# The closing product by 2^14 in the unpacking of gate and up weights, moved from VectorE to ScalarE

## The chip, the cores and the metric

One core of a Trainium2 chip runs the whole kernel. The metric is the device time of one execution in microseconds (us); of the kernel before, three executions are given, and one execution was taken with the hardware profiler.

Engines are written as in the profile: PE is TensorE (PEld its weight loads), DVE is VectorE, ACT is ScalarE, POOL is GpSimd, SP is SyncE, which issues most DMAs.

## The reference, cut to what matters

```
x = x + tanh(g_xattn) * xattn(ctx, ctx, layernorm(x), ssm_kernel, D, head_dim=8)   # 32 heads of 8 channels, 512 steps
x = x + tanh(g_ffn)   * ffn(layernorm(x), gate_up_packed, gate_up_scales, down_packed, down_scales)

# xattn, per head:   kv = k_i * v_j;  out = sum_i (causal_conv(kv, ssm_kernel) + kv * D) * q_i
# ffn:               w = FP4_LUT[nibble] * scale(group of 128 inputs)     (eight 4-bit codes in each int32)
#                    gate, up = x @ w_gu.T (split);  h = silu(gate) * up;  y = h @ w_down.T;  y / rms(y)
```

## The kernel before, in words

Sixteen batches of 256 channels and 512 steps are worked through as 32 heads of 8 channels; a head is a block of 128 rows. Each head goes through an attention part (a causal convolution as matmuls with a Toeplitz matrix of taps) and then, four heads at a time (a group), through the feed-forward part.

The order of every engine's work is written out by hand, as one in-order stream for each engine with semaphores between them. The streams have two stages.

**The opening** (about the first 104 us) does the attention of heads 0 to 3, in a loop over heads on PE and ACT, and written out line by line on DVE. For a head h the pieces that matter are these.
- ACT `take_q(h+1)` (L662, L663) copies the turned q rows out of PSUM; `pairs_high(h+1, 0)` and `(h+1, 1)` (L679) round the two halves of the products k*v to f16.
- POOL `pairs(h, n)` (L810, L812) makes those products, `pairs_low(h+1, n)` (L836) the f16 rest of each half; a few one-column operations (L842 to L862) stand between.
- PE `conv(h, n, b)` (L536) convolves quarter n of the head, and `conv(h, 0, 0)` waits for `pairs_low(h, 0)`. `gather(h, n)` (L513) sums a quarter's terms into y_sum; `turn_c`, `turn_q`, `turn_out`, `turn_x` (L482) are transposes. `turn_x(h-1)` waits for `take_q(h+1)`.
- DVE `weigh(h, n)` (L967, L970, L975) multiplies a convolved quarter with q into z, for which `gather(h, n)` waits. `x_low(h)` (L1010) waits for ACT `x_high(h)` (L693).
- ACT `take_sums(h, n)` (L733) copies a gathered quarter into o_cols.

**The ticks** follow: a table of numbered ticks (`TICKS`, `STEPS`) from which every engine takes its pieces in order. There is one gate/up step per tick: PE makes two matmuls (L557, L559), and ACT multiplies the partial sum in PSUM by a ratio of group scales (`rescale`, L711) before PE's next step on the same tile. Every eighth tick ends a pair of tiles: ACT `silu` (L701), DVE `make_h` (L1019), ACT `h_high` (L719), POOL `h_low` (L868).

**The unpacking of gate and up weights** is cut into six batches (`GATE_BATCHES`: five of 512 output columns, a last one of 256), each one pass of two functions on DVE. `gate_bits` (L1090 to L1096) separates the sizes and signs of the 4-bit codes with integer operations. `gate_values` (L1106, twice) shifts them so that each code becomes the bits of a small f16 number in `w_gu`, and then (L1112) multiplies the batch in place by 2^14 to bring the numbers to their values; that product posts `w_scaled`, for which PE waits at the first gate/up step on a batch's tiles. Batches 0 to 3 are unpacked in the opening, at about 21, 41, 64 and 77 us, and batches 4 and 5 at ticks 24 and 44 (bits) and two ticks later (values). The down weights are unpacked likewise on DVE (`down_bits` L1039 to L1050, `down_values` L1060 to L1080).

Of the kernel before, what the change touches and what calls it, by code (L numbers as in the profile page):

```python
# [31 lines left out]
ALU = mybir.AluOpType  # L32
ACT = mybir.ActivationFunctionType
# [4 lines left out]
P = 128  # L38
# [47 lines left out]
def place(tick, stage, *what):  # L86
    TICKS.setdefault(int(tick), []).append((stage,) + what)
# [3 lines left out]
for _at in range(GROUPS * IC):  # L91
    _tick = TILE_TICKS * (2 * _at + 1) + 1 + STEP_TICKS * (LB - 1)
# [49 lines left out]
GATE_BATCHES = [(0, 2), (2, 2), (4, 2), (6, 2), (8, 2), (10, 1)]  # L142
# [10 lines left out]
for _tick, _batch in GATE_AT.items():  # L153
    place(_tick, "gate_bits", _batch)
    place(_tick + 2, "gate_values", _batch)
DOWN_STEPS = 2 * len(DOWN_BATCHES) + 4


# [6 lines left out]
def wait(eng, sem, count):  # L165

    if not isinstance(count, int) or count > 0:
        eng.wait_ge(sem, count)


def flamingo_block(nc, x, ctx, x_columns, ctx_columns, g_xattn, g_ffn, taps, skip, gu_packed, gu_scales, dn_packed, dn_scales,
                   identity, out):
    with ExitStack() as es:
        def sb(name, shape, dt):
            return es.enter_context(nc.sbuf_tensor(name, shape, dt))
# [4 lines left out]
        def sem(name):  # L180
            return es.enter_context(nc.semaphore(name))
# [7 lines left out]
        w_gu = sb("w_gu", [P, LB, 2 * INNER], F16)  # L189
# [64 lines left out]
        def h_at(g, part, c, rows):  # L254

            if g % 2 == 0:
                return h_even[:, part, c, rows]
            return (odd_high, odd_low)[part][:, c, rows]
# [22 lines left out]
        def y_home(head):  # L281
# [23 lines left out]
        bits_done, w_scaled, scales_split, rows_stored = (  # L305
            sem("bits_done"), sem("w_scaled"), sem("scales_split"), sem("rows_stored"))
        step_ready, step_done, step_scaled = sem("step_ready"), sem("step_done"), sem("step_scaled")
        dn_spread, dn_scaled = sem("dn_spread"), sem("dn_scaled")

        c_peak, x_moments, c_clamped, x_aggr, c_pow, var_ready, c_recip = (  # L310
            sem("c_peak"), sem("x_moments"), sem("c_clamped"), sem("x_aggr"), sem("c_pow"), sem("var_ready"),
# [28 lines left out]
        def rows_of(tensor, head, half):  # L340
            return tensor[8 * half:8 * half + 8, head * HD:head * HD + HD, :].rearrange("b i l -> i b l")

        def load_x(eng, head):
            wait(eng, x1_ready, head - 3)
            for half in range(2):
                eng.dma_start(x_in[64 * half:64 * half + 64, head % 4, :],
                              rows_of(x, head, half)).then_inc(x_loaded[head % 4], 16)
# [128 lines left out]
        def _(pe):  # L476
# [91 lines left out]
            def down(head, c):  # L568
# [3 lines left out]
                if c == 0:  # L572
                    if head == 0:
                        pe.wait_ge(dn_scaled, DOWN_STEPS)
                        pe.wait_ge(o_ready, EARLY * LB)
# [71 lines left out]
        def _(act):  # L647
            def scale_rows(head):
                act.wait_ge(c_recip, head + 1)
                act.activation(c_in[:, head % 2, :], c_in[:, head % 2, :], ACT.Copy,  # L650
                               scale=small(head, CREC)).then_inc(c_rows_ready, 1)

            def make_q(head):
                wait(act, q_turned, head)
                act.wait_ge(q_affine, head + 1)
                act.activation(q_rows[:, :], x_in[:, head % 4, :], ACT.Identity, scale=small(head, QS),
                               bias=small(head, QB)).then_inc(q_rows_ready, 1)

            def extend(dst, bank, done, scale):

                src = bank[:, :].rearrange("p (g c) -> p g c", c=HALF)
                act.activation(dst[:, :, 0:HALF], src, ACT.Copy, scale=scale).then_inc(done, 1)  # L662
                act.activation(dst[:, :, HALF:EXT], src[:, :, 0:EXT - HALF], ACT.Copy, scale=scale).then_inc(done, 1)  # L663

            def take_c(head):
                wait(act, pairs_ready, head * 4)
                act.wait_ge(c_turned, head + 1)
                extend(c_cols, turn_a, c_cols_ready, 32.0)

            def take_q(head):  # L670
                wait(act, z_filled, (head - 1) * LB * 3)
                act.wait_ge(q_turned, head + 1)
                extend(q_cols[:, head % 2], turn_b, q_cols_ready, 1.0)

            def pairs_high(head, n):
                if n == 0:
                    wait(act, conv_done, (head - 1) * LB)
                act.wait_ge(pairs_ready, head * 4 + 2 * n + 2)
                act.activation(pair_hi[:, head % 2, 4 * n:4 * n + 4, :], pair32[:, 4 * n:4 * n + 4, :],  # L679
                               ACT.Copy).then_inc(pairs_hi, 1)  # L680
# [33 lines left out]
            def h_high(g, u):  # L714
                pair = g * IC + u
                if u == 0 and g >= 2:
                    act.wait_ge(y_done, (g - 1) * QUAD)
                act.wait_ge(h_ready, pair + 1)
                act.activation(h_at(g, 0, u, slice(0, ROWS)), silu_g[:, pair % 2, :],  # L719
                               ACT.Copy).then_inc(h_hi, 1)  # L720
# [8 lines left out]
            def take_sums(head, n):  # L729
                if n == 0:  # L730
                    wait(act, out_turned, head - 1)
                act.wait_ge(gathered, head * LB + n + 1)
                act.activation(o_cols[:, head % 2, n, :], y_sum[:, n * P:n * P + P], ACT.Copy).then_inc(o_ready, 1)  # L733

            load_x(act, 0)
            act.dma_start(ident[:, :], identity).then_inc(ident_in, 16)
            act.dma_start(gate_scales[:, :, :], gu_scales).then_inc(scales_in, 16)
# [15 lines left out]
            for head in range(OPEN):  # L753
                if head > 0:
                    scale_rows(head + 1)
                    take_sums(head - 1, 3)
                make_q(head + 1)
                take_c(head + 1)
                take_sums(head, 0)
                if head > 0:  # L760
                    normalise(head - 1)
                take_sums(head, 1)
                take_q(head + 1)
                pairs_high(head + 1, 0)
                if head > 0:
                    x_high(head - 1)
                pairs_high(head + 1, 1)
                take_sums(head, 2)
            take_sums(OPEN - 1, 3)
            for tick in range(FIRST_TICK, LAST_TICK):  # L770
                step = STEPS.get(tick)
                if step:
                    g, tile, k = step
                    if k < LB - 1:
                        rescale(g, tile, k)
                    elif tile % 2 == 0:
                        silu(g, tile // 2)
                for stage, *what in TICKS.get(tick, []):
                    if stage == "gather":
                        take_sums(*what)  # L780
                    elif stage == "scale_rows":
                        scale_rows(*what)
                    elif stage == "take_c":
                        take_c(*what)
                    elif stage == "make_q":
                        make_q(*what)
                    elif stage == "take_q":
                        take_q(*what)
                    elif stage == "high":
                        pairs_high(*what)  # L790
                    elif stage == "normalise":
                        normalise(*what)
                    elif stage == "x_high":
                        x_high(*what)
                    elif stage == "square_y":
                        square_y(*what)
                    elif stage == "h_high":
                        h_high(*what)


        @block.gpsimd
# [129 lines left out]
        def _(dve):  # L931
# [96 lines left out]
            bits = [0]  # L1028
# [70 lines left out]
            def gate_values(batch):  # L1099
                first, count = GATE_BATCHES[batch]  # L1100
                size = gate_size[:, 0:gate_words(batch)[1]]
                dve.wait_ge(bits_done, bits[0])
                half = count * P // 2
                for late in range(2):
                    start = first * P + late * half
                    dve.tensor_scalar(gate_words_out[:, :, start:start + half], size.rearrange("p (b j) -> p b j", b=LB),  # L1106
                                      1 if late else 9, -0x71FF7200, ALU.logical_shift_left,
                                      ALU.bitwise_and).then_inc(bits_done, 1)
                bits[0] += 2
                dve.wait_ge(bits_done, bits[0])  # L1110
                cols = slice(first * 2 * P, (first + count) * 2 * P)
                dve.tensor_scalar(w_gu[:, :, cols], w_gu[:, :, cols], 2.0 ** 14, None, ALU.mult).then_inc(w_scaled, 1)  # L1112

            def split_scales():

# [103 lines left out]

            weigh(2, 0)  # L1220
            gate_values(2)
            weigh(2, 1)
            add_attention(1)
# [103 lines left out]
```

## Time and profile before

| | us |
|---|---|
| median of 3 runs (lowest to highest) | 938.06 (936.42 to 938.78) |
| the profiled execution's own time | 938.59 |
| span of its instructions | 936.8 |
| granted TensorE clock, mean | 0.985 |

| engine | busy us (share of the span) |
|---|---|
| PE | 863.2 (92%) |
| DVE | 623.1 (67%) |
| ACT | 592.4 (63%) |
| POOL | 641.6 (68%) |

By the chain of work that ended last, followed back from the end, PE holds 74% of the span, DVE 11%, ACT 8%, issue 4%, POOL 2%. Over the 104 us from 216 to 320 us, PE is busy for 102.05 us; in the opening and in the first ticks, from 104 to 216 us, it is busy for less: 28.46 of 36 us from 104 to 140, 30.59 of 40 us from 140 to 180, 28.28 of 36 us from 180 to 216.

How to read the rows: a row of the timeline gives the start in us, the duration in us, engine, line, operation, what is written from what, its shape and count, and in brackets the idle time of the engine ahead of it with the work that ended it. Durations of one engine's neighbours overlap a little, so the time from one start to the next is what an instruction costs its engine.

### The profile page before, as it was taken

The numbers are of one execution on the slowest core, as the hardware profiler recorded it, in microseconds if no ns is written. First come the engines' busy times: TensorE is split into PE (matmuls) and PEld (weight loads), VectorE is DVE, ScalarE is ACT, GpSimd is POOL, SyncE is SP. The second block draws the span as 40 slices with busy tenths as digits, with TensorE's granted clock in tenths as the row PEclk, the third lists the DMA queues.
The fourth block names the chain that finished last, engine by engine and source line by source line (L and its number), as shares of the span: only waits on it lengthen the run. The fifth ranks groups of instructions, "written<-read, shape, count | busy, mean of one in ns | idle before, by whom it ended". The sixth has DMA issues, their size and how long they took to land.

```text
span 936.8 us, 14160 instructions
## 1 busy us (share of the span) xinstructions
PE 863.2 (92%) x4994; PEld 497.9 (53%) x4994; DVE 623.1 (67%) x1246; ACT 592.4 (63%) x964; POOL 641.6 (68%) x645
## 2 busy tenths in 40 slices
PE   2999677779999999999999999999999999999997
PEld 1889444445555555555555555555555555543443
DVE  6789889877666767677766767777677766511110
ACT  3335366766777776666776776767666766677740
POOL 6766544588888788878887888878887877212121
PEclk9999898999999999999999999999999999999999
DMA  5115010344434333433334442323443320000001
GB/s 160 65 44 113 27 35 14 78 81 81 92 72 84 79 68 81 86 90 88 92 90 92 92 84 69 86 62 78 92 90 87 90 70 12 12 12 13 21 15 42
DMA packets 80117, 64.14 MB, mean 68 GB/s; under 512 B 51312, under 2 KB 61168, under 8 KB 79920
## 3 DMA queue, kind: packets, MB, share of 16 engines
q1 hardware_dynamic: 79040, 61.06, 28.4%
q10 hardware_dynamic: 1008, 2.20, 0.7%
q8 instruction: 39, 0.64, 0.5%
q14 instruction: 30, 0.25, 0.1%
HBM read 54.71 MB, written 8.53 MB: 68 GB/s over the span
## 4 chain that ended last, share of the span: by engine, by line
PE 74%; DVE 11%; ACT 8%; issue 4%; POOL 2%; DMA 1%; SPq 0%; ACTq 0%; POOLq 0%; DVEq 0%
PE conv L536 19%; PE gate_up L557 13%; PE gate_up L559 12%; PE y_sum L587 7%; PE y_sum L586 7%; PE y_sum L585 7%; ACT gate_up L711 3%; ACT pair_hi L679 2%; PE y_sum L513 2%; PE turn_a L482 2%; DVE o_cols L986 2%; DVE z L967 2%; PE turn_b L482 1%; PE gate_up L536 1%; DVE z L970 1%
## 5 line engine op out<-in xcount | busy, mean ns | idle before, releaser
L711 ACT ACTIVATE gate_up<-gate_up,step_scale 128x512 f32<-128x512 f32 x528 | 342.6, 662 | 179.2 <-PE gate_up L559 176.5
L557 PE MATMUL gate_up<-xn_cols,w_gu 128*128 128x512 f16 x704 | 269.4, 383 | 17.5 <-ACT gate_up L711 13.6
L559 PE MATMUL gate_up<-xn_cols,w_gu 128*128 128x512 f16 x704 | 268.5, 381 | 0.0
L536 PE MATMUL conv<-pair_hi,t_in 128*128 128x288 f16 x1184 | 243.9, 290 | 24.5 <-DVE z L975 16.7
L536 PEld LDWEIGHTS conv<-pair_hi,t_in 128*128 128x128 f16 x1184 | 116.1, 99 | 109.3 <-DVE z L975 23.1
L986 DVE TENSOR_REDUCE o_cols<-z 128x128 f32<-128x1280 f32 x112 | 166.3, 1485 | 3.1 <-issue 0.3
L836 POOL TENSOR_TENSOR pair_lo<-pair,pair_hi 128x1152 f16<-128x1152 f32 x64 | 152.6, 2397 | 11.9 <-ACT pair_hi L679 11.8
L810 POOL TENSOR_TENSOR pair<-c_cols 128x1024 f32<-128x1024 f32 x64 | 144.7, 2260 | 18.2 <-ACT c_cols L663 15.1
L1019 DVE SCALAR_TENSOR_TENSOR silu_g<-gate_up,step_scale,silu_g 128x512 f32<-128x512 f32 x88 | 65.8, 747 | 122.8 <-PE gate_up L559 122.8
L967 DVE TENSOR_TENSOR z<-conv,q_cols 128x512 f32<-128x512 f32 x120 | 82.5, 688 | 79.6 <-PE conv L536 79.0
L536 PE MATMUL conv<-pair_lo,t_in 128*128 128x288 f16 x592 | 123.2, 290 | 0.0
L557 PEld LDWEIGHTS gate_up<-xn_cols,w_gu 128*128 128x128 f16 x704 | 69.1, 98 | 99.2 <-ACT gate_up L711 41.0
L559 PEld LDWEIGHTS gate_up<-xn_cols,w_gu 128*128 128x128 f16 x704 | 69.3, 98 | 49.1 <-issue 1.3
L868 POOL TENSOR_TENSOR h_odd<-silu_g,packed_gu 128x512 f16<-128x512 f32 x44 | 51.0, 1159 | 63.7 <-ACT packed_gu L719 63.3
L868 POOL TENSOR_TENSOR h_even<-silu_g,h_even 128x512 f16<-128x512 f32 x44 | 51.0, 1159 | 60.0 <-ACT h_even L719 59.5
L701 ACT ACTIVATE silu_g<-gate_up,step_scale 128x512 f32<-128x512 f32 x88 | 60.7, 690 | 46.9 <-PE gate_up L559 43.4
L679 ACT ACTIVATE pair_hi<-pair 128x1152 f16<-128x1152 f32 x64 | 74.2, 1162 | 2.3 <-POOL pair L812 2.3
L536 PEld LDWEIGHTS conv<-pair_lo,t_in 128*128 128x128 f16 x592 | 58.8, 99 | 15.7
L585 PE MATMUL y_sum<-w_dn,h_even 128*128 128x512 f16 x176 | 66.7, 379 | 0.0
L586 PE MATMUL y_sum<-w_dn,h_even 128*128 128x512 f16 x176 | 66.7, 379 | 0.0
L587 PE MATMUL y_sum<-w_dn,h_even 128*128 128x512 f16 x176 | 66.7, 379 | 0.0
L970 DVE TENSOR_TENSOR z<-conv,q_cols 128x384 f32<-128x384 f32 x120 | 65.8, 549 | 0.0
(145 smaller groups left out, 1232.6 us busy)
## 6 DMA issues: line engine op xcount, KB each, us to landing
c_cols<-ctx_columns SPq DMA_DIRECT2D x24, 384.0 KB, 4.5
q_cols<-x_columns SPq DMA_DIRECT2D x24, 384.0 KB, 5.7
c_in<-ctx SPq DMA_DIRECT2D x64, 128.0 KB
t_in<-toeplitz_taps SPq DMA_DIRECT2D x32, 256.0 KB, 5.9
out<-x SPq DMA_DIRECT2D x64, 128.0 KB
x_in<-x SPq DMA_DIRECT2D x62, 128.0 KB
col_factors<-factor_rows SPq DMA_DIRECT2D x12, 192.0 KB, 5.0
more_factors<-factor_rows SPq DMA_DIRECT2D x12, 192.0 KB, 4.5
```

What stands on the lines that cost most here:

```text
L536: mm = pe.matmul(conv_home(head, n)[:, half, 0:PAIRS], w, m[:, head % 2, 2 * b + half, :], start=(b == 0 and part == 0 and m is pair_hi), ...
L557: pe.matmul(bank, w, xn_cols[:, g % 2, 0, k, :], start=(k == 0), stop=False, skip_group_check=(k > 0))
L559: mm = pe.matmul(bank, w, xn_cols[:, g % 2, 1, k, :], start=False, stop=True, skip_group_check=(k > 0))
L585: pe.matmul(bank, h_at(g, 0, c, rows), w_dn[:, 0, c, :], start=(c == 0), stop=False)
L586: pe.matmul(bank, h_at(g, 0, c, rows), w_dn[:, 1, c, :], start=False, stop=False)
L587: mm = pe.matmul(bank, h_at(g, 1, c, rows), w_dn[:, 0, c, :], start=False, stop=(c == IC - 1))
L711: act.activation(bank, bank, ACT.Copy, scale=step_scale[:, k, up * IC + u:up * IC + u + 1]).then_inc(step_scaled, 1)
L810: pool.tensor_tensor(pair32[:, g, 0:4 * HALF].rearrange("p g (d c) -> p g d c", d=4), spread(first, 0, 4), spread(first, 8, 4), ALU.mult). ...
L836: pool.tensor_tensor(pair_lo[:, head % 2, g, :], pair32[:, g, :], pair_hi[:, head % 2, g, :], ALU.subtract).then_inc(pairs_lo, 1)
L868: pool.tensor_tensor(h_at(g, 1, u, rows), silu_g[:, pair % 2, :], h_at(g, 0, u, rows), ALU.subtract).then_inc(h_lo, 1)
L967: dve.tensor_tensor(spread(first[:, :, 0:HALF], 2 * (HALF + 8), 4), spread(y, HALF, 4), spread(ql, 0, 4), ALU.mult).then_inc(z_filled, 1)
L986: dve.tensor_reduce(o_cols[:, head % 2, n, :].rearrange("p (g c) -> p g c", g=2), z[:, n % 2].rearrange("p g (s c) w -> p g c s w", s=SLOT ...
```

## The change

The product by 2^14 is taken out of DVE's `gate_values`. The two shifts now post a new semaphore, `values_placed`, once each. A new function on ACT, `lift(batch)`, waits until both shifts of its batch are done and multiplies the batch in place by 2^14 as an activation Copy with a scale, and that posts `w_scaled`. In the opening, `lift(head)` stands between `take_sums(head, 1)` and `take_q(head + 1)`, one for each of heads 0 to 3; batches 4 and 5 get theirs at ticks 28 and 48, two ticks after their values, behind what ACT has at that tick already. The work done is the same, with six instructions moved.

```diff
 for _tick, _batch in GATE_AT.items():
     place(_tick, "gate_bits", _batch)
     place(_tick + 2, "gate_values", _batch)
+    place(_tick + 4, "lift", _batch)
...
+            def lift(batch):
+
+                first, count = GATE_BATCHES[batch]
+                act.wait_ge(values_placed, 2 * batch + 2)
+                cols = slice(first * 2 * P, (first + count) * 2 * P)
+                act.activation(w_gu[:, :, cols], w_gu[:, :, cols], ACT.Copy, scale=2.0 ** 14).then_inc(w_scaled, 1)
...
                 take_sums(head, 1)
+                lift(head)
                 take_q(head + 1)
                 pairs_high(head + 1, 0)
...
                     elif stage == "h_high":
                         h_high(*what)
+                    elif stage == "lift":
+                        lift(*what)
...
                     dve.tensor_scalar(gate_words_out[:, :, start:start + half], size.rearrange("p (b j) -> p b j", b=LB),
                                       1 if late else 9, -0x71FF7200, ALU.logical_shift_left,
-                                      ALU.bitwise_and).then_inc(bits_done, 1)
-                bits[0] += 2
-                dve.wait_ge(bits_done, bits[0])
-                cols = slice(first * 2 * P, (first + count) * 2 * P)
-                dve.tensor_scalar(w_gu[:, :, cols], w_gu[:, :, cols], 2.0 ** 14, None, ALU.mult).then_inc(w_scaled, 1)
+                                      ALU.bitwise_and).then_inc(values_placed, 1)
```

ACT's stream in head 1 of the opening, before, from `make_q(2)` to `x_high(0)` (y_sum to o_cols is `take_sums`, turn_b to q_cols is `take_q`):

```order
L656 ACTIVATE more_factors<-x_in,head_small 128x512
L662 ACTIVATE c_cols<-turn_a 128x8x64
L663 ACTIVATE c_cols<-turn_a 128x8x32
L733 ACTIVATE o_cols<-y_sum 128x128
L685 ACTIVATE xn_rows<-x,head_small 128x512
L733 ACTIVATE o_cols<-y_sum 128x128
L662 ACTIVATE q_cols<-turn_b 128x8x64
L663 ACTIVATE q_cols<-turn_b 128x8x32
L679 ACTIVATE pair_hi<-pair 128x1152
L693 ACTIVATE xn_cols<-turn_b 128x4x128
```

The same piece in the changed kernel, whose lines are numbered one higher up to there:

```order
L657 ACTIVATE more_factors<-x_in,head_small 128x512
L663 ACTIVATE c_cols<-turn_a 128x8x64
L664 ACTIVATE c_cols<-turn_a 128x8x32
L734 ACTIVATE o_cols<-y_sum 128x128
L686 ACTIVATE xn_rows<-x,head_small 128x512
L734 ACTIVATE o_cols<-y_sum 128x128
L741 ACTIVATE w_gu<-w_gu 128x4x512
L663 ACTIVATE q_cols<-turn_b 128x8x64
L664 ACTIVATE q_cols<-turn_b 128x8x32
L680 ACTIVATE pair_hi<-pair 128x1152
L694 ACTIVATE xn_cols<-turn_b 128x4x128
```

The product over 128x4x512 (L741) now stands ahead of `take_q(2)`, and with it ahead of `pairs_high(2, 0)` and `x_high(0)`.

ACT's stream in the ticks about batch 4, before, from the silu at tick 26 to `h_high` at tick 31:

```order
L701 ACTIVATE silu_g<-gate_up,step_scale 128x512
L711 ACTIVATE gate_up<-gate_up,step_scale 128x512 x2
L662 ACTIVATE q_cols<-turn_b 128x8x64
L663 ACTIVATE q_cols<-turn_b 128x8x32
L711 ACTIVATE gate_up<-gate_up,step_scale 128x512 x2
L719 ACTIVATE h_even<-silu_g 128x512
```

And in the changed kernel:

```order
L702 ACTIVATE silu_g<-gate_up,step_scale 128x512
L712 ACTIVATE gate_up<-gate_up,step_scale 128x512 x2
L663 ACTIVATE q_cols<-turn_b 128x8x64
L664 ACTIVATE q_cols<-turn_b 128x8x32
L741 ACTIVATE w_gu<-w_gu 128x4x512
L712 ACTIVATE gate_up<-gate_up,step_scale 128x512 x2
L720 ACTIVATE h_even<-silu_g 128x512
```

The product stands behind `take_q(6)` and ahead of the rescales of ticks 29 and 31.

## Rows read from the trace of the kernel before

**Rows 1.** Line 1112, the moved product: count, ns min/median/max, starts, shapes.
```profile
L1112 DVE TENSOR_SCALAR w_gu<-w_gu x6: 426/694/694, 21.8 to 176.8; 128x2048 f16<-128x2048 f16 x5, 128x1024 f16<-128x1024 f16 x1
```
**Rows 2.** ACT's groups by line and shape: count, busy us, mean ns of one, idle before.
```profile
L679 ACT ACTIVATE pair_hi<-pair 128x1152 f16<-128x1152 f32 x64 | 74.2, 1162 | 2.3 <-POOL pair L812 2.3
...
L719 ACT ACTIVATE h_even<-silu_g 128x512 f16<-128x512 f32 x44 | 27.5, 625 | 9.2 <-DVE silu_g L1019 9.1
```
**Rows 3.** Timeline of ACT in the opening (take_q(1), take_q(2), x_high(2)).
```profile
32.25 0.60 ACT L662 ACTIVATE q_cols<-turn_b 128x512 f32<-128x512 f32 x1 [0.16 <-PE turn_b L482]
...
53.39 0.60 ACT L662 ACTIVATE q_cols<-turn_b 128x512 f32<-128x512 f32 x1
...
92.04 0.60 ACT L693 ACTIVATE xn_cols<-turn_b 128x512 f16<-128x512 f32 x1 [0.45 <-PE turn_b L482]
```
**Rows 4.** Timeline of POOL in the opening (pairs_low (1,0), (2,0), (2,1), (3,0)).
```profile
34.25 2.38 POOL L836 TENSOR_TENSOR pair_lo<-pair,pair_hi 128x1152 f16<-128x1152 f32 x1 [2.33 <-ACT pair_hi L679]
...
55.39 2.38 POOL L836 TENSOR_TENSOR pair_lo<-pair,pair_hi 128x1152 f16<-128x1152 f32 x1 [2.98 <-ACT pair_hi L679]
...
59.54 2.38 POOL L836 TENSOR_TENSOR pair_lo<-pair,pair_hi 128x1152 f16<-128x1152 f32 x1
...
74.07 2.40 POOL L836 TENSOR_TENSOR pair_lo<-pair,pair_hi 128x1152 f16<-128x1152 f32 x1 [3.01 <-ACT pair_hi L679]
```
**Rows 5.** Timeline of PE in the opening (first matmuls of conv and gather).
```profile
37.14 0.41 PE L536 MATMUL conv<-pair_hi,t_in 128*128 128x288 f16 x2
...
44.25 3.14 PE L513 MATMUL y_sum<-z,ident 128*128 128x128 f32 x18 [1.98 <-DVE z L975]
...
50.64 2.21 PE L513 MATMUL y_sum<-z,ident 128*128 128x128 f32 x18
...
58.55 0.41 PE L536 MATMUL conv<-pair_hi,t_in 128*128 128x288 f16 x2
...
63.88 2.28 PE L513 MATMUL y_sum<-z,ident 128*128 128x128 f32 x18 [0.48 <-DVE z L975]
...
68.64 2.21 PE L513 MATMUL y_sum<-z,ident 128*128 128x128 f32 x18
...
76.61 0.41 PE L536 MATMUL conv<-pair_hi,t_in 128*128 128x288 f16 x2
```
**Rows 6.** Timeline of DVE in the opening.
```profile
37.00 2.34 DVE L1186 TENSOR_SCALAR step_scale<-gate_s 128x11 f32<-128x11 f32 x1
...
42.76 0.68 DVE L967 TENSOR_TENSOR z<-conv,q_cols 128x512 f32<-128x512 f32 x1
...
59.58 2.89 DVE L1096 TENSOR_TENSOR x<-x 128x512 int32<-128x512 int32 x1
...
93.69 0.68 DVE L1010 TENSOR_TENSOR xn_cols<-turn_b,xn_cols 128x512 f16<-128x512 f32 x1
...
99.21 2.36 DVE L1075 TENSOR_TENSOR w_dn<-h_even,h_odd 128x2048 f16<-128x2048 f16 x2
```
**Rows 7.** Busy time of PE by stretches: length, PE busy (count), granted clock, DMA share, GB/s.
```profile
44.25:48.90 4.65, 4.65 (x26) 0.63 0.14 46
```
**Rows 8.** Timeline of PE in the first ticks.
```profile
129.81 0.42 PE L536 MATMUL conv<-pair_hi,t_in 128*128 128x288 f16 x2 [1.82 <-DVE z L975]
...
153.05 1.08 PE L482 MATMUL turn_a<-ident,o_cols 128*128 128x128 f32 x4 [2.19 <-DVE o_cols L986]
```
**Rows 9.** Timeline of DVE about batches 4 and 5.
```profile
148.77 0.69 DVE L1112 TENSOR_SCALAR w_gu<-w_gu 128x2048 f16<-128x2048 f16 x1
149.38 0.74 DVE L1019 SCALAR_TENSOR_TENSOR silu_g<-gate_up,step_scale,silu_g 128x512 f32<-128x512 f32 x1
...
178.33 0.69 DVE L967 TENSOR_TENSOR z<-conv,q_cols 128x512 f32<-128x512 f32 x1 [1.13 <-PE conv L536]
```
**Rows 10.** Timeline of ACT about batch 4.
```profile
146.69 0.71 ACT L711 ACTIVATE gate_up<-gate_up,step_scale 128x512 f32<-128x512 f32 x1
...
155.08 0.69 ACT L701 ACTIVATE silu_g<-gate_up,step_scale 128x512 f32<-128x512 f32 x1 [3.17 <-PE gate_up L559]
```

More of the change, by code:

```diff
@@ L307, in flamingo_block @@
         step_ready, step_done, step_scaled = sem("step_ready"), sem("step_done"), sem("step_scaled")
-        dn_spread, dn_scaled = sem("dn_spread"), sem("dn_scaled")
+        dn_spread, dn_scaled, values_placed = sem("dn_spread"), sem("dn_scaled"), sem("values_placed")
         c_peak, x_moments, c_clamped, x_aggr, c_pow, var_ready, c_recip = (
```

## The prediction, made before the changed kernel ran

> **What bounds the kernel now.** I read the page and the stretches first: from 216 us on TensorE is busy nearly without a gap (102.05 of 104 us, in the section on the profile), and before that it is not. The six products start between 21.8 and 176.8 us [rows 1], so only that part can change, and whatever shift is left behind it is carried unchanged to the end. Next I read the groups of line 1112 and of ScalarE, for the two prices. Then I read the timelines of the four engines side by side in the opening, to see who sets each start of TensorE. It is not one engine. VectorE sets `gather(1, 0)`, where TensorE had idled 1.98 us [rows 5]; GpSimd's f16 rest sets `conv(3, 0)`, which starts at 76.61 [rows 5], 0.14 us behind the end of `pairs_low(3, 0)` at 74.07 + 2.40 = 76.47 [rows 4]; and at the end of the opening VectorE does, with its down weights until 99.21 + 2.36 = 101.57 [rows 6]. ScalarE is idle for most of that time, but what it does is short and waited for: `take_q`, then `pairs_high`, then GpSimd's `pairs_low`, then `conv` of the next head.
>
> **The prices.** VectorE gives up 694 ns in each of five batches and 426 ns in the last [rows 1]; the step from one start to the next is 149.38 - 148.77 = 0.61 us [rows 9], and about 0.1 us of it was the wait behind the shifts, so 0.7 us of the stream. The Copy on ScalarE over 2048 elements is not in the trace. The nearest rows, both with f16 written, are 625 ns for 512 elements and 1162 ns for 1152 [rows 2]: 0.839 ns for each element more, so 1162 + 896 x 0.839 = 1914 ns. A neighbour overlaps by 0.1 us, so it costs the stream 1.8 us, and the half batch (1024) 0.95 us. The ends: at best as fast as on VectorE, 0.69 us, at worst four times the 512 row, 2.5 us. I take 1.8, since the longer of the two rows lies nearest.
>
> The Trainium skill (ScalarE: Activation LUTs, Rules for kernel authors) speaks against the move: for a multiplication use VectorE, which is up to about three times faster in 16-bit types. Its formula in What ACT_TABLE_LOAD costs, 186 ns + 0.833 ns per element, would make the Copy 1.89 us, an estimate from that page; VectorE's 694 ns agrees with the ratio. By that rule alone the six products would cost 5 x 1.2 + 0.6 = 6.6 us more; but it counts engine time and not who waits.
>
> **The opening, head by head**, as TensorE's start against before.
>
> *Head 0.* The shifts end before 21.8 [rows 1], so `lift(0)` does not wait. `take_q(1)`, at 32.25 after 0.16 us of idle [rows 3], is 1.55 us late, and with it `pairs_high(1, 0)`. `pairs_low(1, 0)` ended at 34.25 + 2.38 = 36.63 [rows 4], now 38.2, and `conv(1, 0)`, at 37.14 [rows 5], starts 1.2 us late. Meanwhile VectorE's L1186 took 2.34 us from 37.00 on eleven columns [rows 6], until GpSimd's second half was done; it is now held only by the first half, until 38.2. The second half, later too, then blocks one operation of `gate_bits(1)` for some 2.4 us. The operations up to the end of the shifts are 2.7 us: 38.2 + 2.7 + 2.2 = 43.1, and without L1112 `weigh(1, 0)` follows at once, against 42.76 [rows 6]. So `gather(1, 0)` is **+0.3** late: most of the delay falls into a wait that was there.
>
> *Clock.* TensorE now idles 1.98 + 0.3 - 1.2 = 1.1 us ahead of `gather(1, 0)`, since `conv(1, 0)` and what follows came later. Before, the clock granted from 44.25 to 48.90 was 0.63 [rows 7], so mostly the lower level (1.2 of 2.4 GHz): from `gather(1, 0)` to `gather(1, 1)` it took 50.64 - 44.25 = 6.39 us, where the same work a head later took 68.64 - 63.88 = 4.76 [rows 5]. An idle of 1.82 us ahead of 129.81 was followed by matmuls of full speed (0.42 us) [rows 8], so I expect 1.1 us to keep the clock: -1.6, together **-1.3**.
>
> *Head 1.* `take_sums(1, 1)` is 1.3 us early, the lift takes 1.8: `take_q(2)`, at 53.39 [rows 3], is 0.5 late. `pairs_low(2, 0)` ends at 55.39 + 2.38 + 0.5 = 58.3 [rows 4] and `conv(2, 0)` starts within **-0.1** of its 58.55 [rows 5], because 0.6 us of slack was there. But VectorE gains: L1096 lasted 2.89 us from 59.58 [rows 6], the time of `pairs_low(2, 1)` from 59.54 to 61.92 [rows 4]. Now `gate_bits(2)` is held by the first half and runs through in the gap to the second. So `gather(2, 0)` waits for TensorE alone: before, TensorE's work from 58.55 on was done at 63.88 - 0.48 of idle = 63.40, so with the 0.1 it starts at 63.3 against 63.88 [rows 5]: **-0.6**.
>
> *Head 2.* The lift adds 1.8, and there is no slack ahead of `conv(3, 0)`: **+1.2**.
>
> *Head 3.* Again 1.8, now 3.0 us on ScalarE. `x_high(2)`, from 92.04 to 92.64 [rows 3], ends at 95.6; `x_low(2)` had begun at 93.69 [rows 6], 1.05 us after it could, so it is 1.95 late. The down weights behind it collide with GpSimd's two halves, which are late too, one block each (before, one and a half), for which I put 0.25. VectorE ends the opening **+2.2** late, and TensorE's first step of the ticks waits for it.
>
> **The ticks.** *Batch 4.* VectorE is the bound here: `make_h` at 149.38 stood right behind L1112 [rows 9], and its sum released TensorE at 153.05 after 2.19 us of idle [rows 8]. That is 0.7 us earlier. ScalarE comes to `lift(4)` at 146.7, where its next rescale stood [rows 10], and waits until the shifts are done at 148.75; the lift ends its share at 150.6, and two rescales and `h_high` (1.6 us) are queued behind it. TensorE's step at tick 32 is then 3.7 us late. Both fall into waits that were there: TensorE needed `make_h` and then the sum until 153.05, ScalarE had 3.17 us of idle ahead of the silu at 155.08 [rows 10]. So **-0.7**. *Batch 5.* `weigh` behind L1112 had 1.13 us of idle ahead of it at 178.33 [rows 9], so nothing is won; ScalarE is 1.9 us late for four steps, which end at TensorE's next wait for a sum: 0.
>
> **Sum.** +2.2 - 0.7 = +1.5 us. Against the profiled execution's own 938.59 that is 940.1; this execution lies 0.5 us above the median of the runs, 938.06, against which I predict **939.6**. A measurement of this kernel can tell about 0.3%, 2.8 us, from no change, so this is no change: below 935.2 is faster, above 940.9 slower.
>
> **The rivals.**
>
> *A, the lateness arrives whole (slower).* Each lift delays `take_q`, and nothing is given back: 1.2 for head 0, 1.8 less 0.6 of slack for head 1, 1.8 and 1.8, together 6.0, less 0.7 at batch 4: +5.3, so 943.4. For it: conv waits for `pairs_low` in heads 3 and 4 already. Against it: `gather(1, 0)` and `gather(2, 0)` waited for VectorE. It decides at `gather(1, 0)`: if the clock still drops there (1.6 us) and L1096 is still blocked, most of this stands. A Copy of 2.5 us would add to the same side. The skill's rule above is of this kind.
>
> *B, ScalarE's wait at tick 28 (slower).* ScalarE's in-order queue stands 2 us behind VectorE with the rescales behind it. If the catching up ahead of 155.08 fails, 1.9 us (the lift's own time and a little more) stays and the 0.7 is not won: 1.5 + 0.7 + 1.9 = +4.1, so 942.2. Against it: the idle of 3.17 us.
>
> *C, the lifts are hidden (faster).* If only VectorE's time counts, 0.7 at `gather(1, 0)`, 0.7 at batch 4 and the clock's 1.6 are won and the lifts lie in ScalarE's idle: -3.0, so 935.1. For it: ScalarE idles most of the opening. Against it: the zero slack at 76.61, and the queue order, which puts the lift ahead of `take_q`.
>
> That the product does not move is excluded by the order of the streams.
>
> **Chances and range.** My forecast 0.58 (no change 0.48, and by its unknown sizes, the Copy's 0.69 to 2.5 us over three heads and the order in which VectorE and GpSimd block each other, some 2.4 us a time, slower 0.08 and faster 0.02). A 0.20 (slower 0.18), B 0.10 (slower 0.09), C 0.12 (faster 0.09); their remainders, 0.06, are no change. So faster 0.11, no change 0.54, slower 0.35. The range reaches from 935.8, short of C's price, to 943.2, short of A's, which leaves out about half of each.
>
> **What would show it.** Six Copies of about 1.9 and 1.05 us on ScalarE; `conv(1, 0)` late by 1.2 us; full clock from `gather(1, 0)` on; `gather(2, 0)` about 0.6 early; `conv(3, 0)` about 1.2 late; the end of the last down weights at 101.57 + 2.2 = 103.8; ScalarE idle for 2 us ahead of `lift(4)`. A lower clock in a stretch of the opening where it was full, or another pairing of VectorE's and GpSimd's operations, would make the sum wrong by 1.6 to 2.4 us each.

## The result, and the profile after

| | before | after |
|---|---|---|
| median of 20 executions each (lowest to highest), us | 938.04 (936.01 to 939.41) | 941.44 (938.50 to 942.46) |
| ratio, 95% interval | | 1.0039 [1.0032, 1.0046] |
| profiled execution: own time, span, mean clock | 938.59, 936.8, 0.985 | 941.79, 939.3, 0.986 |

The change costs 3.4 us. That is slower, just beyond the 0.3% that a measurement tells, 1.8 us above the forecast of 939.6 and inside its range. One thing is needed to read the median: eight of the twenty executions of before lie from 936.0 to 936.7 and most others from 938.0 to 939.4, while eighteen of after lie from 940.9 to 942.5, so the median of before moves with how many executions fall in its lower group.

The page of after, its busy shares and the chain that ended last (shares of the span):

```profile
PE 863.0 (92%) x4994; PEld 496.1 (53%) x4994; DVE 620.5 (66%) x1240; ACT 601.3 (64%) x970; POOL 639.8 (68%) x645
...
PE 70%; ACT 10%; DVE 10%; POOL 4%; issue 4%; DMA 1%; ACTq 0%; POOLq 0%; DVEq 0%
```

TensorE's work is what it was (863.2 before). VectorE gives up 2.6 us, ScalarE takes on 8.9, and the chain has moved from TensorE (74%) to ScalarE and GpSimd (8 and 2% before, 10 and 4% now).

The moved product in ScalarE's groups (count, ns min/median/max, starts, shapes), against [rows 1]:

```profile
L741 ACT ACTIVATE w_gu<-w_gu x6: 1057/1902/1910, 32.0 to 178.3; 128x2048 f16<-128x2048 f16 x5, 128x1024 f16<-128x1024 f16 x1
```

ScalarE's timeline in the opening of after, the first three lifts with what stands behind them, against [rows 3]:

```profile
31.97 1.90 ACT L741 ACTIVATE w_gu<-w_gu 128x2048 f16<-128x2048 f16 x1
33.77 0.59 ACT L663 ACTIVATE q_cols<-turn_b 128x512 f32<-128x512 f32 x1
...
51.96 1.90 ACT L741 ACTIVATE w_gu<-w_gu 128x2048 f16<-128x2048 f16 x1
53.76 0.59 ACT L663 ACTIVATE q_cols<-turn_b 128x512 f32<-128x512 f32 x1
...
71.33 1.91 ACT L741 ACTIVATE w_gu<-w_gu 128x2048 f16<-128x2048 f16 x1
73.13 0.59 ACT L663 ACTIVATE q_cols<-turn_b 128x512 f32<-128x512 f32 x1
```

No lift waits for its shifts, and each holds `take_q` back. TensorE's timeline of the same stretch, the starts that the prediction walked by, against [rows 5]:

```profile
38.29 0.41 PE L537 MATMUL conv<-pair_hi,t_in 128*128 128x288 f16 x2 [0.99 <-POOL pair_lo L847]
...
44.77 2.29 PE L514 MATMUL y_sum<-z,ident 128*128 128x128 f32 x18 [1.36 <-DVE z L986]
...
49.54 2.21 PE L514 MATMUL y_sum<-z,ident 128*128 128x128 f32 x18
...
58.28 0.41 PE L537 MATMUL conv<-pair_hi,t_in 128*128 128x288 f16 x2 [0.67 <-POOL pair_lo L847]
...
62.97 2.21 PE L514 MATMUL y_sum<-z,ident 128*128 128x128 f32 x18
...
77.64 0.41 PE L537 MATMUL conv<-pair_hi,t_in 128*128 128x288 f16 x2 [0.89 <-POOL pair_lo L847]
```

Where before only `gather` waited in this stretch, for VectorE, each first `conv` of a head now waits for GpSimd's f16 rest. Pieces of the chain that ended last in after, from 51 to 95 us (start us, us, what), show why:

```profile
52.06 0.17 ACT w_gu L741
...
52.35 1.41 issue
53.76 0.59 ACT q_cols L663
...
71.44 1.80 ACT w_gu L741
73.24 0.48 ACT q_cols L663
74.00 1.06 ACT pair_hi L680
75.13 2.38 POOL pair_lo L847
77.64 0.90 PE conv L537 x6
...
90.80 1.80 ACT w_gu L741
```

The lifts of heads 2 and 3 stand on the chain, with 1.80 us each. That of head 1 stands on it too, though its time is mostly written as "issue": ScalarE was at that lift from 51.96 to 53.86 us, as its timeline above shows. Only that of head 0 does not. To stand on the chain of after is not yet to cost time against before: `conv(2, 0)`, behind the lift of head 1, starts at 58.28 against 58.55 [rows 5]. From lift to lift it is 90.80 - 71.44 = 19.36 us, and the first `conv` of heads 3 and 4 stand 97.01 - 77.64 = 19.37 us apart, against 94.90 - 76.61 = 18.29 before: a loop through ScalarE, GpSimd and TensorE, in which the lift lies.

The first gate step on TensorE, in after and in before:

```profile
113.78 0.38 PE L558 MATMUL gate_up<-xn_cols,w_gu 128*128 128x512 f16 x1
```

```profile
112.06 0.38 PE L557 MATMUL gate_up<-xn_cols,w_gu 128*128 128x512 f16 x1
```

It is 1.72 us late, the steps from 136 to 147 us 1.67, those from 162 to 173 us 1.53, and from 182 us on all are 2.6 late, to the end.

### The profile page after: what moved, and what is told of

It is laid out like the page before. It is cut to its first block, busy times and chain, and to the rows that moved or that the text cites. A ratio compares the mean times of both kernels' runs of the same rounds, so it can differ in the third digit from the quotient of the medians.

```text
span 939.3 us, 14160 instructions
## 1 busy us (share of the span) xinstructions
PE 863.0 (92%) x4994; PEld 496.1 (53%) x4994; DVE 620.5 (66%) x1240; ACT 601.3 (64%) x970; POOL 639.8 (68%) x645
## 4 chain that ended last, share of the span: by engine, by line
PE 70%; ACT 10%; DVE 10%; POOL 4%; issue 4%; DMA 1%; ACTq 0%; POOLq 0%; DVEq 0%
PE conv L537 17%; PE gate_up L558 13%; PE gate_up L560 12%; PE y_sum L587 7%; PE y_sum L588 7%; PE y_sum L586 7%; ACT gate_up L712 3%; ACT pair_hi L680 3%; POOL pair L821 2%; PE turn_a L483 2%; DVE o_cols L997 2%; DVE z L978 1%; PE turn_b L483 1%; DVE z L981 1%; PE gate_up L537 1%
```

## The experiments

Ratios are to the kernel before, run on the same chip beside each. Starts of TensorE are taken from the start of `gather(0, 0)`, at 25.32 in the first profile of before, where two profiles began differently; the first gate step stands 112.06 - 25.32 = 86.74 us behind it in before and 88.47 in after.

**The opening alone, and the ticks alone.** The first kernel lifts heads 0 to 3 on ScalarE and multiplies batches 4 and 5 on VectorE; the second does the reverse.

```diff
-    place(_tick + 4, "lift", _batch)
...
+                if batch >= OPEN:
+                    dve.wait_ge(values_placed, 2 * batch + 2)
+                    cols = slice(first * 2 * P, (first + count) * 2 * P)
+                    dve.tensor_scalar(w_gu[:, :, cols], w_gu[:, :, cols], 2.0 ** 14, None, ALU.mult).then_inc(w_scaled, 1)
```

> The four lifts of the opening stay on ScalarE ahead of take_q, the products of batches 4 and 5 go back to VectorE in the ticks. First theory: the lateness of take_q is all of the opening's loss, 2.1 us at the end of the opening in the traces, and the rest of the loss lies at batches 4 and 5. Then this runs at 1.0022 of the kernel before (+2.1 us). Rival: the loss of the whole, 3.4 us, is the opening's, and what the traces show at batch 5 is the chance of the granted clock: then 1.0036 (+3.4 us).

> The products of batches 0 to 3 are on VectorE as before, those of batches 4 and 5 on ScalarE at ticks 28 and 48. First theory: ScalarE's wait for VectorE at tick 28 eats the 0.7 us that VectorE wins, and the longer stretch of low clock behind batch 5 adds 1.1: together +0.9 us, 1.0010. Rival: only the opening loses, so 1.000 (within 0.3 us).

Measured: 942.29 against 938.19, 1.0038 [1.0026, 1.0051], for the opening alone; 937.52, 0.9993 [0.9984, 1.0001], for the ticks alone. The opening carries the whole loss. In the profile of the opening alone TensorE is 1.73 us late at the first gate step and 2.54 from 182 us on, step for step what after shows (1.72 and 2.6), although nothing is lifted in its ticks. So the microsecond that after loses between 173 and 182 us is not the price of `lift(5)`.

**The lift without the relief, and the relief without the lift.** One kernel leaves every product on VectorE and adds a Copy with a scale of 1 on ScalarE, in the place of the lifts of heads 0 to 3, for which TensorE waits. The other takes the product away from both engines.

```diff
+                act.activation(w_gu[:, :, cols], w_gu[:, :, cols], ACT.Copy, scale=1.0).then_inc(w_scaled, 1)
```

```diff
-                lift(head)
...
-                                      ALU.bitwise_and).then_inc(values_placed, 1)
+                                      ALU.bitwise_and).then_inc(w_scaled, 1)
```

> All six products stay on VectorE; ScalarE makes an additional in-place Copy with factor 1.0 of batches 0 to 3 where the lifts of the opening stand. This is the lateness of take_q alone, without what VectorE wins. First theory: VectorE's 0.7 us per batch is worth about 0.7 at gather(1, 0) and nothing behind it, and the idle ahead of gather(1, 0) is then about 1.7 us, which may or may not keep the clock: +2.8 us (1.0030), up to +4.4 if the clock drops. Rival: VectorE's time is worth nothing in the opening: the same as the opening's lifts alone, +2.1 us.

> The product by 2^14 is left out on both engines, so gate and up weights are too small by 2^14; all other work is done. This is what VectorE's six products cost before. First theory: 0.7 us and the clock's 1.6 us at gather(1, 0), 0.7 at batch 4: -3.0 us (0.9968). Rival: VectorE's products lay beside other work: no change, 1.000.

Measured: 943.49, 1.0052 [1.0037, 1.0066], with the Copy added; 933.81, 0.9956 [0.9944, 0.9968], without the product. At the first gate step the kernel with the Copy is 4.3 us late (91.08 against 86.74 us), the one without the product 2.8 early (83.93). So the place costs even where nothing moves, and the product on VectorE is worth taking away: both halves of the change are real, of opposite sign. At the first gate step the two add up: 4.3 - 2.8 = 1.5 us, where the change measures 1.7. By the medians they do not, +5.3 and -4.4 us leave +0.9 and not +3.4. In the ticks the two kernels are not the two halves of the change, since the one adds nothing to batches 4 and 5 and the other leaves their products out; how the rest of the gap comes about stays open.

**Two heads at a time.** Only heads 0 and 1, or only heads 2 and 3, are lifted on ScalarE; the rest stays on VectorE. Since both engines now post `w_scaled`, TensorE waits for all four of the opening's batches at its first gate step, some 20 us behind the last of them.

```diff
-                lift(head)
+                if head in (0, 1):
+                    lift(head)
```

> Only the products of heads 0 and 1 are lifts on ScalarE, ahead of take_q as in the change; those of heads 2 and 3 and of batches 4 and 5 stay on VectorE. First theory, the prediction's walk by heads: what these two lifts delay falls into waits of TensorE that were there, and the clock that is kept at gather(1, 0) pays for the rest, so gather(2, 0) is early by some 0.6 us as in the change, and conv(3, 0), set by GpSimd, is on time: a ratio of 0.999 to 1.000. Rival, the lateness of take_q arrives whole: 1.2 us for each of the two heads, 1.0026.

> Only the products of heads 2 and 3 are lifts on ScalarE, ahead of take_q as in the change; the other four stay on VectorE. First theory: these two find no slack ahead of conv(3, 0) and of the last down weights and carry the loss, 1.8 us each on ScalarE with up to 0.7 us of VectorE won back, +2.3 to +3.5 us: a ratio of 1.0025 to 1.0037. Rival, every head loses alike: half of the change's loss, 1.0019.

Measured: 936.91 against 937.36, 1.0001 [0.9989, 1.0014], for heads 0 and 1; 940.96, 1.0043 [1.0027, 1.0059], for heads 2 and 3. The walk by heads holds: the first two lifts fall into waits that were there, the last two carry the loss, and half of it for each pair (1.0019) is outside the interval.

**Another place in ScalarE's queue.** The opening's lift goes further ahead, before `normalise`, between the two halves of `take_sums`, with the ticks as in the change; the ticks' lifts go five ticks back; and both.

```diff
+                lift(head)
...
                 take_sums(head, 1)
-                lift(head)
                 take_q(head + 1)
```

```diff
-    place(_tick + 4, "lift", _batch)
+    place(_tick + 9, "lift", _batch)
```

> The lifts of heads 0 to 3 stand ahead of normalise instead of ahead of take_q, where ScalarE of the changed kernel was idle for some 4 us per head and the shifts are done; batches 4 and 5 are lifted at ticks 28 and 48 as in the change. If the lateness of take_q behind the lift is what costs, take_q is on time again, VectorE is relieved of its product and the opening gains what it gained with the product left out (2.8 us at the first gate step): a ratio of about 0.996 to 0.997. If any lift on ScalarE in the opening costs, or the order in which VectorE and GpSimd block each other decides, the ratio is 1.000 or above.

> The change, with the lifts of batches 4 and 5 at ticks 33 and 53 instead of 28 and 48, behind the work that waited for them in the queue (ahead of tick 32 TensorE idled 3.5 us for a rescale behind the lift). First theory, the whole loss comes from the opening: no change against the change, a ratio of 1.0038 to the kernel before. Rival, the lift at tick 28 or 48 costs about a microsecond once the opening is 2 us late: 1.0028 or less.

> All six products on ScalarE, the opening's ahead of normalise, the ticks' at 33 and 53. If both places are idle time of ScalarE, the kernel comes to what it is with the product left out, 0.9956, or a little above, 0.997. If the place does not matter, 1.0038 as in the change.

> The change itself, on the chip of these runs: 1.0039, as measured at first.

| kernel | median us (before beside it: 937.81) | ratio, 95% interval |
|---|---|---|
| opening's lifts ahead of normalise | 935.42 | 0.9975 [0.9966, 0.9984] |
| ticks' lifts later | 941.38 | 1.0041 [1.0028, 1.0054] |
| both | 934.79 | 0.9966 [0.9954, 0.9978] |
| the change again | 942.40 | 1.0051 [1.0038, 1.0064] |

The later ticks alone change nothing that can be told from the change. The place in the opening turns a loss of 4.6 us (the change, measured again beside these runs; 3.4 at first) into 2.4 us of gain. With both places changed the kernel is 3.0 us faster than before, though its interval overlaps that of the opening's place alone. At the first gate step the kernel with the opening's place stands 83.92 us behind `gather(0, 0)`, the kernel without the product 83.93, before 86.74: there the lifts cost nothing. ScalarE's timeline with the lift ahead of `normalise`:

```profile
27.21 1.90 ACT L741 ACTIVATE w_gu<-w_gu 128x2048 f16<-128x2048 f16 x1
31.29 0.28 ACT L734 ACTIVATE o_cols<-y_sum 128x128 f32<-128x128 f32 x1 [2.17 <-PE y_sum L514]
31.73 0.60 ACT L663 ACTIVATE q_cols<-turn_b 128x512 f32<-128x512 f32 x1 [0.16 <-PE turn_b L483]
```

The lift has the same 1.90 us, but ScalarE is still idle for 2.17 us behind it, and `take_q` waits 0.16 us for TensorE, exactly as before the change [rows 3].

**The kernel before, profiled again, twice.** Unchanged.

> The kernel before, unchanged, in another profiled execution. If the clock that TensorE is granted at gather(1, 0) after 1.98 us of idle differs between executions of one kernel (it was at the lower level in the first profile, and full in the run with heads 2 and 3 alone), then an execution with a mean clock of 0.990 and a span of about 934.7 has full clock from 44 to 50 us, and gather(1, 1) follows gather(1, 0) after some 5.4 us instead of 6.39; one with 0.985 and 936.2 to 936.8 looks like the first profile. If the idle time alone decides, every execution has 0.72 in that stretch.

> The same as the run beside it, one more execution of the kernel before.

One execution came out at 938.51 (span 936.5, clock 0.985), the other at 936.58 (span 934.8, clock 0.990). TensorE's timeline of the first execution:

```profile
44.02 3.24 PE L513 MATMUL y_sum<-z,ident 128*128 128x128 f32 x18 [1.98 <-DVE z L975]
50.41 2.21 PE L513 MATMUL y_sum<-z,ident 128*128 128x128 f32 x18
```

and of the second:

```profile
44.51 2.29 PE L513 MATMUL y_sum<-z,ident 128*128 128x128 f32 x18 [1.98 <-DVE z L975]
49.96 2.29 PE L513 MATMUL y_sum<-z,ident 128*128 128x128 f32 x18 [0.52 <-DVE z L975]
```

Busy time by stretches in the first (length, PE, PEld, DVE, ACT, POOL, granted clock, DMA share, GB/s):

```profile
44.25:48.90 4.65, 4.65 (x28) 4.33 (x28) 4.58 (x12) 0.28 (x1) 4.21 (x4) 0.63 0.10 33
...
172.00:182.00 10.00, 8.66 (x48) 5.03 (x47) 8.64 (x11) 7.09 (x12) 3.94 (x3) 0.86 0.61 152
```

and in the second:

```profile
44.25:48.90 4.65, 4.39 (x37) 4.05 (x38) 4.58 (x13) 0.28 (x1) 4.65 (x4) 1.00 0.14 48
...
172.00:182.00 10.00, 8.21 (x53) 4.96 (x51) 9.61 (x15) 7.74 (x14) 4.70 (x3) 1.00 0.56 131
```

The idle time ahead of `gather(1, 0)` is 1.98 us in both, and in [rows 5] too. The first runs on at 0.63, as [rows 7] show, and reaches `gather(1, 1)` 6.39 us later; the second keeps the full 2.4 GHz and needs 5.45. It is 1.17 us earlier at the first gate step than the first profile of before, and from 182 us on, where it keeps the clock once more, 2.0 us. These are the two groups of the result: of the 56 executions of before that were timed beside the other experiments, 16 have a mean clock of 0.990 or 0.991 and spans from 934.2 to 935.0 us, the other 40 one of 0.983 to 0.985 and spans from 935.0 to 937.3.

## Why the prediction was right and wrong

The walk through the opening, step by step, in the two executions that were profiled first:

| step | forecast | profile after, against before |
|---|---|---|
| the Copy over 2048 elements, us | 1.91 | 1.90 |
| the half batch, as it costs the stream | 0.95 | 179.26 - 178.30 = 0.96 |
| `conv(1, 0)` | +1.2 | 38.29 - 37.14 = +1.15 |
| `gather(1, 0)` | +0.3 | 44.77 - 44.25 = +0.52 |
| `gather(1, 1)`, behind the clock | -1.3 | 49.54 - 50.64 = -1.10 |
| `conv(2, 0)` | -0.1 | 58.28 - 58.55 = -0.27 |
| `gather(2, 0)` | -0.6 | 62.97 - 63.88 = -0.91 |
| `conv(3, 0)` | +1.2 | 77.64 - 76.61 = +1.03 |
| end of the last down weights | +2.2 | 101.31 + 2.36 = 103.67, +2.10 |

**Right** was the mechanism: ScalarE's order decides, not its load; most of heads 0 and 1's delay falls into waits, heads 2 and 3 find no slack. ([Rows 5] show no idle ahead of `conv(3, 0)`: TensorE came to it just as GpSimd was done, so there was no slack, though GpSimd did not set it alone.) Two heads at a time show it by themselves, and so do the starts of after beside those of the execution of before that keeps its clock, where TensorE's and VectorE's timelines have:

```profile
62.87 2.21 PE L513 MATMUL y_sum<-z,ident 128*128 128x128 f32 x18
...
75.83 0.41 PE L536 MATMUL conv<-pair_hi,t_in 128*128 128x288 f16 x2 [0.20 <-POOL pair_lo L836]
...
94.12 0.41 PE L536 MATMUL conv<-pair_hi,t_in 128*128 128x288 f16 x2 [0.85 <-POOL pair_lo L836]
```

```profile
59.16 0.69 DVE L1096 TENSOR_TENSOR x<-x 128x512 int32<-128x512 int32 x1
```

and VectorE's timeline of after

```profile
59.25 0.69 DVE L1107 TENSOR_TENSOR x<-x 128x512 int32<-128x512 int32 x1
```

Against that execution `gather(2, 0)` is 0.10 us late in after, `conv(3, 0)` 1.81, and the first `conv` of head 4 97.01 - 94.12 = 2.89. So the lifts of heads 0 and 1 together cost 0.1 us there (0.36 if counted from `gather(0, 1)`, which that execution reached 0.26 later), those of heads 2 and 3 1.7 and 1.1.

Rival A (+5.3), that the lateness arrives whole, named two signs, and neither decides by itself: in after the clock is full at `gather(1, 0)`, and L1107, the operation that was held for 2.89 us [rows 6], takes 0.69 us, but the execution of before that keeps its clock shows both as well. What speaks against A is that heads 0 and 1 cost next to nothing. Rival B fails since the ticks' lifts lose nothing by themselves (0.9993). Rival C (-3.0) was not what this change does, but it is what the same lifts do in the other place: 2.4 to 3.0 us faster.

The Trainium skill's rule for multiplications (ScalarE: Activation LUTs, Rules for kernel authors), which puts VectorE at up to about three times faster in bf16, agrees with the durations here in f16, 694 against 1902 ns; the prediction's estimate from it was 6.6 us for the six products. Its formula in What ACT_TABLE_LOAD costs, 1.89 us for this Copy as an estimate, agrees with the 1.902 measured. But the kernel with both places changed does all six on ScalarE and is 3.0 us faster than with VectorE: the rule compares durations, and here the shorter one lay on the chain.

The +2.10 at the end of the opening is in part luck. `x_low(2)` starts 94.93 - 93.69 = 1.24 us late and not 1.95, since `x_high(2)` had 0.45 us of idle ahead of it [rows 3] that took up part of the delay. The operation behind it takes 1.47 us in after and 0.61 in before, 0.86 more, where the prediction had put 0.25 for all such collisions. VectorE's timeline there, in before and in after:

```profile
94.29 0.61 DVE L1044 TENSOR_SCALAR h_even<-h_even 128x256 int32<-128x256 int32 x1
```

```profile
94.93 0.69 DVE L1021 TENSOR_TENSOR xn_cols<-turn_b,xn_cols 128x512 f16<-128x512 f32 x1
95.54 1.47 DVE L1055 TENSOR_SCALAR h_even<-h_even 128x256 int32<-128x256 int32 x1
...
101.31 2.36 DVE L1086 TENSOR_TENSOR w_dn<-h_even,h_odd 128x2048 f16<-128x2048 f16 x2
```

**Wrong** was the sum, in three terms.

*The step Clock, "-1.6, together -1.3".* The prediction took the lower clock from 44.25 to 48.90 for a property of the kernel before, which a shorter idle would undo. It is a property of an execution: the second execution profiled above waits the same 1.98 us and keeps the clock. So the 1.6 us are won back only from those executions that lose them. Against such a one after ends 939.3 - 936.8 = 2.5 us later; against the one that keeps its clock 939.3 - 934.8 = 4.5. The median of +3.4 lies between: as an estimate, twelve times 2.5 and eight times 4.5 make 3.3 in the mean. With this term at nothing for those, the prediction's +2.2 for the opening becomes 3.8; the two profiles with that clock kept stand 113.78 - 110.89 = 2.9 apart at the first gate step. The step was too large for them besides: with its clock kept, the execution of before waits 0.52 us for VectorE ahead of `gather(1, 1)`, so the clock was worth 6.39 - 5.45 = 0.94 us to it and not 1.6, which makes 3.1.

*Batch 4, "-0.7".* Measured -0.14 (1.53 after it, 1.67 ahead of it). VectorE gave up its 0.7 us and ScalarE's wait came as forecast, the catching up did not. Timelines of after, VectorE:

```profile
150.29 0.74 DVE L1030 SCALAR_TENSOR_TENSOR silu_g<-gate_up,step_scale,silu_g 128x512 f32<-128x512 f32 x1
...
152.32 1.49 DVE L997 TENSOR_REDUCE o_cols<-z 128x128 f32<-128x1280 f32 x1
```

ScalarE:

```profile
150.40 1.91 ACT L741 ACTIVATE w_gu<-w_gu 128x2048 f16<-128x2048 f16 x1 [1.90 <-DVE w_gu L1117]
152.22 1.22 ACT L712 ACTIVATE gate_up<-gate_up,step_scale 128x512 f32<-128x512 f32 x2
```

and TensorE:

```profile
152.92 0.61 PE L558 MATMUL gate_up<-xn_cols,w_gu 128*128 128x512 f16 x1 [3.53 <-ACT gate_up L712]
...
154.17 0.63 PE L560 MATMUL gate_up<-xn_cols,w_gu 128*128 128x512 f16 x1
154.60 1.06 PE L483 MATMUL turn_a<-ident,o_cols 128*128 128x128 f32 x4
```

`make_h` is 0.91 us late [rows 9] where TensorE is 1.67: the 0.7 was won there. Its sum is ready at 152.32 + 1.49 = 153.81. But four gate matmuls that before ran ahead of [rows 8] now start only when the rescale behind the lift is done, 3.53 us idle, and run at 1.2 GHz, 0.42 us a step; the transposes that need the sum start 0.8 us behind it. At the 0.21 us a step of full clock (147.56 to 147.77 in before) they would have been done at 153.8, when the sum was: the wait was there to take the delay, as the prediction said, but not at half clock. The experiments bear it out in part. The two kernels with the opening's lifts ahead of `normalise` differ here by the place of this lift alone: with it at tick 28 TensorE wins 0.14 us against before over this stretch, with it at tick 33 0.76. In the kernel with only the ticks' lifts later nothing is won (2.57 late ahead of it, 2.77 behind); L1101, the first operation of `gate_bits(4)`, takes 1.37 us there and 0.42 in the other two and in after.

*Batch 5, "0".* The opening alone, without this lift, loses the same in this stretch, so the lift is not the cause. But 1.1 us is lost here, by the clock: after 3.29 us of idle ahead of `conv` at 173.24 (171.72 before, the same 3.29) after runs 5.4 us at 1.2 GHz, before 3.2. TensorE's timeline of before, and of after, the first and the last of these matmuls in each:

```profile
171.72 0.66 PE L536 MATMUL conv<-pair_hi,t_in 128*128 128x288 f16 x2 [3.29 <-DVE z L975]
...
174.95 0.51 PE L536 MATMUL conv<-pair_hi,t_in 128*128 128x288 f16 x2
```

```profile
173.24 0.66 PE L537 MATMUL conv<-pair_hi,t_in 128*128 128x288 f16 x2 [3.29 <-DVE z L986]
...
178.66 0.51 PE L537 MATMUL conv<-pair_hi,t_in 128*128 128x288 f16 x2
```

In the profile with the ticks' lifts later this stretch costs nothing more than before (2.76 us late ahead of it, 2.73 behind), and yet it ends as late as after (span 939.5 against 939.3): there 1.2 us went between 123 and 136 us, at a granted clock of 0.79 from 124 to 140 us where before had 0.90. That such a stretch is paid in one execution and not in another is shown; what decides it was not tried.

So +1.5 was right in kind and too small. In the profiled pair it lacked 0.6 us at batch 4 and 1.1 at 173 us, while only 1.7 of the opening's 2.2 was left at the first gate step: 1.5 + 0.6 + 1.1 - 0.5 = 2.7, against 2.6 from 182 us on. Most of that 0.5 is the clock again: behind the same 5.87 us of idle TensorE takes 7.26 us from its first `conv` of the ticks to the first gate step in before (granted 0.62), 6.87 in after and in the execution of before that keeps its clock (0.73 in both). In the median it lacked besides the executions of before that never lost what the clock step gave back. The chance of "slower" (0.35) should have been above that of "no change".

## What to carry to other kernels

An in-order queue makes the place of an operation worth more than the engine: the same six products cost 3.4 to 4.6 us ahead of `take_q`, and the kernel is 3.0 us faster with them ahead of an idle stretch whose inputs are ready; look for the slot with idle time behind it and the operands already there, and check who is queued next. A lower clock seen in one profile may be that execution's own: before a sum credits it to a change, profile the kernel before a second time. For differences under half a per cent, set two profiled executions of the same clock side by side, and read the median beside them.

## What the runs showed of the hardware

The same idle of TensorE is not always followed by the same clock. Ahead of `gather(1, 0)` 1.98 us were followed by 0.63 in two profiles of before and by full clock in a third and in the kernel with heads 2 and 3 alone; with the added Copy 2.08 us were followed by full clock, in TensorE's timeline of that kernel:

```profile
44.19 2.28 PE L513 MATMUL y_sum<-z,ident 128*128 128x128 f32 x18 [2.08 <-DVE z L985]
```

Ahead of the `conv` at some 172 us an idle of 3.29 us was followed by 3.2 us at 1.2 GHz in the first profile of before and by 5.4 us in after. TensorE's timeline of the execution of before at 934.8 us has the same idle, and full length behind it:

```profile
170.92 0.42 PE L536 MATMUL conv<-pair_hi,t_in 128*128 128x288 f16 x2 [3.30 <-DVE z L975]
171.18 0.41 PE L536 MATMUL conv<-pair_lo,t_in 128*128 128x288 f16 x2
```

The Trainium skill (TensorE: Matmul & The Clock Gate, What's actually happening) says that the chip watches TensorE's activity without regard to when a kernel starts, so that one kernel changes level at different points from run to run; the three executions of before agree, in that the level differs from one to another; what the chip watches no run here shows. Here that is 1.7 us of 938 (spans 936.5 and 934.8), half of the effect that was to be measured.
